# Channel means taken as products of centred tokens with rstd, ahead of the scaling, in a two-layer MetaFormer on eight cores

## The chip, the cores and the metric

The kernel runs on the 8 cores of one Trainium2 chip, one image of the batch on each core, with no exchange between them. Each core has TensorE (matrix products, PE), VectorE (DVE), ScalarE (ACT), GpSimd (POOL) and SyncE (SP, which only starts transfers here). The metric is the device time of the slowest core, in microseconds (us).

## The reference, cut to what matters

x is 128 channels by 256 pixels per image. Two layers follow, each with a token mixer and a mixture of eight experts:

```python
x = x + _L0_conv_ref(_ln_c(x), ...)          # deformable attention
t = _to_tokens(x); t = t + _L0_ffn_ref(_ln_t(t), ...)
x = _from_tokens(t, x)
x = x + _L1_conv_ref(_ln_c(x), alpha, beta)  # channel attention, the place of the change
t = _to_tokens(x); t = t + _L1_ffn_ref(_ln_t(t), ...)

def _ln_c(v, eps=1e-06):                     # over the channels, for each pixel
    m = jnp.mean(v, axis=1, keepdims=True); s = jnp.var(v, axis=1, keepdims=True)
    return (v - m) / jnp.sqrt(s + eps)

def _L1_conv_ref(x, alpha, beta):
    d = jnp.max(x, axis=(2, 3)); e = jnp.mean(x, axis=(2, 3))
    y = softmax(d[:, :, None] * d[:, None, :] + e[:, :, None] * e[:, None, :], axis=-1)
    f = alpha * jnp.einsum('bc,bcj->bj', d, y) + beta * jnp.einsum('bc,bcj->bj', e, y)
    return broadcast(f over the pixels)
```

So the channel attention needs, for each channel, the maximum d and the mean e over the 256 normalised pixels.

## The kernel before

The 256 pixels are two tiles of 128 tokens (`TT = 2`). A layer norm needs tokens on the partitions and channels along the row; the products with weights need channels on the partitions, so every norm is followed by two TensorE transposes. The order on each engine is written out by hand, and the engines meet only by semaphores. The program has four parts, one after the other on every engine: `attention()`, `experts(0)`, `channels()`, `experts(1)`. The change is in `channels()`.

All of these stand in `channels()`, m = 2 being the third layer norm:

- TensorE adds the last expert's product to the sum and turns it to tokens: `x2t`, tile 0 in PSUM bank `pA`, tile 1 in `pY[0]`. It then runs 7 dummy products of `keep_clock` (into `pH[1]`, which nobody reads).
- VectorE takes the mean and the variance of each token (`statistics`, lines 742 and 744, into `mv`), then in `normalise(2, x2t)` centres tile 1 (line 751, `xn[:, 1]`). GpSimd takes the root (line 1003, `rstd`, variance to the power -0.5, both tiles at once). After the root VectorE centres and scales tile 0 in one instruction (line 753) and ScalarE scales tile 1 (line 591).
- TensorE forms the mean of each channel, two products of `xn` with the column `per_pixel` (1/256), into column 128 of bank `pH[0]` (line 430), and then the two transposes of `xn` into `pB` (line 432).
- Mean branch: ScalarE copies the means into `de[:, 1]` (line 646), TensorE spreads them as a row (line 435), ScalarE forms `mean_part`, e times e (line 649).
- Maximum branch: VectorE takes the maximum over `pB` (line 839, `de[:, 0]`), TensorE spreads it as a row (line 437).
- VectorE joins the branches in `scores_c` (line 843), takes its maximum (line 844), ScalarE the exponential into `chp` (line 651), VectorE the weights `wde` (lines 849 and 850). TensorE adds the result to the tokens (`x3t`, line 445), and the fourth layer norm (m = 3) follows in the same way as the third, with its transposes on line 348. `experts(1)` starts from these.
- Beside that GpSimd splits off the low parts `wl` of the second layer's weights (line 993), three pieces between the two roots: two ahead of `wde` and one behind it.

Of the kernel before, what the change touches and what calls it, by code (L numbers as in the profile page):

```python
# [18 lines left out]
ALU = mybir.AluOpType  # L19
ACT = mybir.ActivationFunctionType  # L20
AX = mybir.AxisListType.X

P = 128
CORES, SIDE = 8, 16
PIX = SIDE * SIDE
TT = PIX // P
# [78 lines left out]
def metaformer(nc, x, xt, params, weights_in, out):  # L105
    ctx = ExitStack()
    with ctx:
        def sb(name, shape, dt=F32):
            return ctx.enter_context(nc.sbuf_tensor(name, shape, dt))

        def pb(name):
            return ctx.enter_context(nc.psum_tensor(name, [P, 512], F32))

        def sem(name):
            return ctx.enter_context(nc.semaphore(name))
# [6 lines left out]
        def col(name):  # L122
# [24 lines left out]
        mv = sb("mv", [P, TT, 2])  # L147
        rstd = sb("rstd", [P, TT])
        xn = sb("xn", [P, TT, P])
# [9 lines left out]
        tm = sb("tm", [P, 2, HEADS, POS])  # L159
        off_mask = sb("off_mask", [P, 2, HEADS])  # L160
        ones = sb("ones", [P, 1])
        per_pixel = sb("per_pixel", [P, 1])
        th = sb("th", [P, 2, GP])
        dist = sb("dist", [P, 3, GP])
        near = dist
# [14 lines left out]
        de = sb("de", [P, 2])  # L180
        ade = sb("ade", [P, 1])
        mean_part = sb("mean_part", [P, P])
        scores_c = sb("scores_c", [P, P])
        nmx = sb("nmx", [P, 1])
        chp = sb("chp", [P, P])
        zs = sb("zs", [P, 1])
        rz = sb("rz", [P, 1])
        wde = sb("wde", [P, 1])
# [24 lines left out]
        pH = [pb(f"pH{i}") for i in range(H_BANKS)]  # L213
# [15 lines left out]

        stats_done, var_done, root_done = sem("stats_done"), sem("var_done"), sem("root_done")  # L230
        mean0_done, r_row_mm, r_row_sb, q_s_done = sem("mean0_done"), sem("r_row_mm"), sem("r_row_sb"), sem("q_s_done")
        xn0_done, centred, xn1_done = sem("xn0_done"), sem("centred"), sem("xn1_done")

        xn0_mm, xn_s_done, xn_c_done = sem("xn0_mm"), sem("xn_s_done"), sem("xn_c_done")
        q_s_mm, q_mm, q_sb, qT_mm, qT_done = sem("q_s_mm"), sem("q_mm"), sem("q_sb"), sem("qT_mm"), sem("qT_done")
# [9 lines left out]
        x2t_mm, xnc_mm, max_done, mean_done = sem("x2t_mm"), sem("xnc_mm"), sem("max_done"), sem("mean_done")  # L245
        mean_mm, mean_row_mm, max_mm, mean_part_done = (sem("mean_mm"), sem("mean_row_mm"), sem("max_mm"),
                                                        sem("mean_part_done"))
# [21 lines left out]
        def tile(a, t):  # L269
            return a[:, t * P:(t + 1) * P]  # L270
# [65 lines left out]
        def _(pe):  # L336
            mm, transpose = nc.tensor.matmul, nc.tensor.transpose

            def keep_clock(n):

                for _ in range(n):
                    mm(pH[1][:], idle[:].to_broadcast([P, P]), idle[:].to_broadcast([P, 4 * P]), start=True, stop=True)  # L342
# [74 lines left out]
            def channels():  # L417

                pe.wait_ge(cb_sb, E // 2)
                pe.wait_ge(acc_most, 1)  # L420
                for t in range(TT):
                    mm(x2t[t], tile(acc, t), ident, start=True, stop=False)
                for t in range(TT):
                    pe.wait_ge(*((last0_done, 1), (prod_done, E))[t])
                    mm(x2t[t], tile(prod[:, (E - 1) % 2], t), ident, start=False, stop=True).then_inc(x2t_mm, 1)
                keep_clock(KEEP["norm"])

                for t in range(TT):
                    pe.wait_ge((xn0_done, xn1_done)[t], 3)
                    mm(pH[0][:, P:P + 1], xn[:, t], per_pixel[:], start=t == 0, stop=t == TT - 1).then_inc(mean_mm, 1)  # L430
                for t in range(TT):
                    transpose(tile(pB, t), xn[:, t], ident).then_inc(xnc_mm, 1)

                pe.wait_ge(mean_done, 1)
                transpose(pH[2][:, 0:P], de[:, 1:2].to_broadcast([P, P]), ident).then_inc(mean_row_mm, 1)
                pe.wait_ge(max_done, 1)
                transpose(pA[:, 0:P], de[:, 0:1].to_broadcast([P, P]), ident).then_inc(max_mm, 1)
                pe.wait_ge(moe_done, 1)
                for t in range(TT):
                    mm(x3t[t], tile(x_moe[0], t), ident, start=True, stop=False)  # L440
                keep_clock(KEEP["outer"])

                pe.wait_ge(wde_done, 1)
                for t in range(TT):
                    mm(x3t[t], wde[:].to_broadcast([P, P]), chp[:], start=False, stop=True).then_inc(x3t_mm, 1)
                mm(pY[0][:, 0:1], chp[:], wde[:], start=True, stop=True).then_inc(f_mm, 1)
                keep_clock(KEEP["norm"])
# [123 lines left out]
            attention()  # L571
            experts(0)
            channels()
            experts(1)


        @block.scalar
        def _(act):
            fn = nc.scalar.activation
# [3 lines left out]
            def load_table(f):  # L583

                fn(table_load[:, loads[0]:loads[0] + 1], half[:, 0:1], f)
                loads[0] += 1

            def normalise(m):
                act.wait_ge(centred, m)
                act.wait_ge(root_done, m + 1)  # L590
                fn(xn[:, 1], xn[:, 1], ACT.Copy, scale=rstd[:, 1:2]).then_inc(xn1_done, 1)

            def weights_hi(n):

# [4 lines left out]
            def attention():  # L599
# [38 lines left out]
                load_table(ACT.Gelu)  # L638
                weights_hi(HI_PIECES["x1t"])
                normalise(1)  # L640

            def channels():
                load_table(ACT.Exp)
                normalise(2)
                act.wait_ge(mean_mm, TT)
                fn(de[:, 1:2], pH[0][:, P:P + 1], ACT.Copy).then_inc(mean_done, 1)
                act.wait_ge(mean_done, 1)
                act.wait_ge(mean_row_mm, 1)
                fn(mean_part[:], pH[2][:, 0:P], ACT.Copy, scale=de[:, 1:2]).then_inc(mean_part_done, 1)
                act.wait_ge(nmx_done, 1)  # L650
                fn(chp[:], scores_c[:], ACT.Exp, bias=nmx[:], accum_out=zs[:]).then_inc(chexp_done, 1)
                load_table(ACT.Gelu)
                normalise(3)
# [57 lines left out]
            attention()  # L711
            experts(0)
            channels()
            experts(1)


        @block.vector
        def _(dve):
            tt, ts, stt, red = (nc.vector.tensor_tensor, nc.vector.tensor_scalar, nc.vector.scalar_tensor_tensor,
                                nc.vector.tensor_reduce)  # L720
# [27 lines left out]

            def normalise(m, src):
                dve.wait_ge(var_done, m + 1)  # L750
                ts(xn[:, 1], src[1], mv[:, 1, 0:1], None, ALU.subtract).then_inc(centred, 1)
                dve.wait_ge(root_done, m + 1)
                ts(xn[:, 0], src[0], mv[:, 0, 0:1], rstd[:, 0:1], ALU.subtract, ALU.mult).then_inc(xn0_done, 1)  # L753

            def attention():
# [70 lines left out]

                statistics(1, x1t)
                normalise(1, x1t)
                dve.wait_ge(par_in, 16)
                gates = par[:, COL["gate0"][0]:COL["gate1"][1]].rearrange("p (l e) -> p l e", l=2)  # L830
# [4 lines left out]
            def channels():  # L835
                statistics(2, x2t)
                normalise(2, x2t)
                dve.wait_ge(xnc_mm, TT)
                red(de[:, 0:1], pB[:, 0:PIX], AX, ALU.max).then_inc(max_done, 1)
                dve.wait_ge(max_done, 1)  # L840
                dve.wait_ge(max_mm, 1)
                dve.wait_ge(mean_part_done, 1)
                link(stt(scores_c[:], pA[:, 0:P], de[:, 0:1], mean_part[:], ALU.mult, ALU.add))
                red(nmx[:], scores_c[:], AX, ALU.max, negate=True).then_inc(nmx_done, 1)

                link(ts(ade[:], de[:, 0:1], col("alpha"), None, ALU.mult))
                link(stt(ade[:], de[:, 1:2], col("beta"), ade[:], ALU.mult, ALU.add))
                dve.wait_ge(chexp_done, 1)
                link(nc.vector.reciprocal(rz[:], zs[:]))
                tt(wde[:], ade[:], rz[:], ALU.mult).then_inc(wde_done, 1)  # L850
                statistics(3, x3t)
                normalise(3, x3t)
# [118 lines left out]

            nc.vector.memset(idle[:], 0.0).then_inc(idle_ready, 1)  # L972
            nc.vector.memset(ones[:], 1.0)
            nc.vector.memset(per_pixel[:], 1.0 / PIX)
            attention()
            experts(0)
            channels()
# [126 lines left out]
```

## Time and profile before

| | us |
|---|---|
| median of 3 runs | 86.03 (85.62 to 86.13) |
| the profiled execution | 85.87 |
| its span on the slowest core (core 1) | 84.1 |
| spans of the eight cores | 83.4 to 84.1 |
| TensorE busy | 75.6 (90% of the span) |
| VectorE, ScalarE, GpSimd busy | 60.5, 59.3, 52.9 |

The profiled execution's time holds 1.8 us beside the span. Times in the rows below count from the span's start on core 1. The mean granted TensorE clock is 0.994 to 1.000 of full speed on every core.

### The profile page before, as it was taken

The page shows a single profiled execution, that of the slowest core. Times are in us where ns is not written, and L with a number is a line of the kernel's source. Part 1 is how long each engine was busy: PE and PEld are TensorE (multiplying, and loading weights), DVE is VectorE, ACT ScalarE, POOL GpSimd, SP SyncE. Part 2 cuts the span into 40 slices and gives each one's busy share as a digit, 9 for nine tenths or more (in the row PEclk, how much of TensorE's full clock was granted, in tenths as well). Part 3 has the DMA queues.
Part 4 walks back from the last instruction along what each step waited for, and adds up shares of the span by engine and source line. Part 5 has one row for each costly group of instructions (what it writes and reads, how often), then busy time and mean ns, then how long its engine had stood idle before and what let it go on. Part 6 is the DMA issues. An engine that isn't in the chain of part 4 may idle for free.

```text
span 84.1 us, 1677 instructions; the slowest of 8 cores (83.4 to 84.1 us)
## 1 busy us (share of the span) xinstructions
PE 75.6 (90%) x541; PEld 62.3 (74%) x541; DVE 60.5 (72%) x177; ACT 59.3 (71%) x140; POOL 52.9 (63%) x61
## 2 busy tenths in 40 slices
PE   5986998799999999999999878789999999999940
PEld 2344356253999999999999644439999999999930
DVE  1154759866997745669998746548899899999790
ACT  4243996596899999999999123834997996876800
POOL 1030020569957999999969099695019999999300
PEclk9999999999999999999999999999999999999997
DMA  0418999999999999999999992520000094000001
GB/s 1 135 43 252 219 241 345 316 318 339 333 298 302 306 316 304 347 339 343 318 312 312 310 396 90 146 103 8 0 0 8 1 222 158 0 0 0 0 0 62
DMA packets 4920, 15.86 MB, mean 189 GB/s; under 512 B 552, under 2 KB 1200, under 8 KB 4912
## 3 DMA queue, kind: packets, MB, share of 16 engines
q1 hardware_dynamic: 3040, 9.58, 36.8%
q0 software_dynamic: 1584, 5.77, 22.9%
q10 hardware_dynamic: 288, 0.41, 1.8%
q8 instruction: 4, 0.07, 0.3%
q14 instruction: 4, 0.03, 0.1%
HBM read 15.62 MB, written 0.14 MB: 187 GB/s over the span
## 4 chain that ended last, share of the span: by engine, by line
PE 33%; POOL 23%; issue 17%; DMA 14%; DVE 6%; ACT 3%; SPq 1%; POOLq 0%; DVEq 0%
POOL wl L993 13%; DMA raw<-in_weights 11%; POOL wh L998 6%; PE pY L513 5%; PE pY L510 4%; PE pY L509 4%; PE pH L450 4%; PE pH L452 4%; PE pH L451 4%; DMA xt_in<-in_xt 4%; POOL rstd L1003 3%; POOL acc L1018 2%; ACT wh L597 1%; PE pH L342 1%; DVE xn L753 1%
## 5 line engine op out<-in xcount | busy, mean ns | idle before, releaser
L993 POOL TENSOR_TENSOR wl<-raw,wh 128x512 fp32r<-128x512 f32 x27 | 34.2, 1287 | 8.1 <-DVE comb L917 4.8
L673 ACT ACTIVATE pH<-pH,par 128x256 f32<-128x256 f32 x60 | 24.0, 450 | 3.3 <-PE pH L452 2.0
L929 DVE TENSOR_TENSOR hl<-pH,hh 128x512 fp32r<-128x512 f32 x30 | 20.4, 689 | 5.2 <-ACT hh L682 4.7
L509 PE MATMUL pY<-hh,wh 128*128 128x256 f32 x64 | 18.1, 283 | 0.0
L513 PE MATMUL pY<-hl,wh 128*128 128x256 f32 x64 | 18.1, 282 | 0.0
L510 PE MATMUL pY<-hh,wl 128*128 128x256 f32 x64 | 17.9, 279 | 0.0
L342 PE MATMUL pH<-idle 128*128 128x512 bf16 x57 | 16.4, 419 | 0.9 <-DVE idle L972 0.9
L450 PE MATMUL pH<-xh,wh 128*128 128x256 f32 x56 | 15.9, 284 | 0.0
L452 PE MATMUL pH<-xl,wh 128*128 128x256 f32 x56 | 15.7, 281 | 0.0
L451 PE MATMUL pH<-xh,wl 128*128 128x256 f32 x56 | 15.6, 279 | 0.0
L682 ACT ACTIVATE hh<-pH 128x512 fp32r<-128x512 f32 x19 | 11.4, 600 | 1.6
L513 PEld LDWEIGHTS pY<-hl,wh 128*128 128x128 f32 x64 | 12.0, 188 | 0.2
L510 PEld LDWEIGHTS pY<-hh,wl 128*128 128x128 f32 x64 | 12.1, 188 | 0.0
L509 PEld LDWEIGHTS pY<-hh,wh 128*128 128x128 f32 x64 | 12.0, 188 | 0.0
L342 PEld LDWEIGHTS pH<-idle 128*128 128x128 bf16 x57 | 6.2, 111 | 6.2 <-issue 1.9
L452 PEld LDWEIGHTS pH<-xl,wh 128*128 128x128 f32 x56 | 10.6, 189 | 0.0
L451 PEld LDWEIGHTS pH<-xh,wl 128*128 128x128 f32 x56 | 10.6, 189 | 0.0
L450 PEld LDWEIGHTS pH<-xh,wh 128*128 128x128 f32 x56 | 10.6, 189 | 0.0
L1018 POOL TENSOR_TENSOR acc<-acc,prod 128x256 f32<-128x256 f32 x10 | 7.4, 736 | 1.3 <-DVE prod L943 1.1
L927 DVE CAST hh<-pH 128x512 fp32r<-128x512 f32 x11 | 7.5, 685 | 0.8 <-ACT pH L673 0.7
L998 POOL DMA_DIRECT2D wh<-in_weights x11 | 6.1, 583 | 2.6 <-DVE att L817 2.6
L1003 POOL TENSOR_TENSOR rstd<-mv,half 128x2 f32<-128x2 f32 x4 | 2.9, 717 | 7.4 <-DVE mv L744 7.4
(221 smaller groups left out, 114.6 us busy)
## 6 DMA issues: line engine op xcount, KB each, us to landing
raw<-in_weights SPq DMA_DIRECT2D x16, 512.0 KB, 9.3
wh<-in_weights POOLq DMA_DIRECT2D x11, 512.0 KB, 16.0
cb<-comb_rows SPq DMA_DIRECT2D x2, 384.0 KB, 4.5
par<-in_params ACTq DMA_DIRECT2D x1, 249.5 KB, 6.8
par<-in_params ACTq DMA_DIRECT2D x1, 152.0 KB, 3.2
xt_in<-in_xt SPq DMA_DIRECT2D x1, 128.0 KB, 3.0
x_c<-in_x SPq DMA_DIRECT2D x1, 128.0 KB, 7.4
out<-x_moe SPq DMA_DIRECT2D x1, 128.0 KB, 1.7
```

The source lines that it names most:

```text
L342: mm(pH[1][:], idle[:].to_broadcast([P, P]), idle[:].to_broadcast([P, 4 * P]), start=True, stop=True)
L450: mm(bank, hi, mh, start=first, stop=False)
L451: mm(bank, lo, mh, start=False, stop=False)
L452: return mm(bank, hi, ml, start=False, stop=last)
L509: mm(y, hi, ring(hh, K)[:, part], start=j == 0, stop=False)
L510: mm(y, lo, ring(hh, K)[:, part], start=False, stop=False)
L513: last = mm(y, hi, ring(hl, K)[:, part], start=False, stop=j == J - 1)
L673: last = fn(one, one, ACT.Gelu, bias=col(f"b1_{n}")[:, t:t + 1])
L682: fn(ring(hh, K), unit_bank(u), ACT.Copy).then_inc(hi_act, 1)
L929: tt(ring(hl, K), unit, ring(hh, K).bitcast(F32), ALU.subtract).then_inc(lo_done, 1)
L993: tt(w_rows(wl, i), raw_rows(i), w_rows(wh, i).bitcast(F32), ALU.subtract).then_inc(w_lo["pool"], 1)
L998: nc.gpsimd.dma_start(flat(wh[e // E][:, e % E]), weights_in[e // E, e % E])\
```

## The change

Both tiles are centred by VectorE while GpSimd takes the root. The centred tiles go to two buffers that are used only later in the stage, tile 0 to `scores_c` and tile 1 to `chp` (together `xd`). The mean of a channel is now the product of the centred tile with `rstd` in place of the scaled tile with 1/256, and the factor 1/256 moves into ScalarE's copy. TensorE's two mean products wait for the root and the two centrings and no longer for the scaled tiles; the transposes behind them now wait for the scaled tiles themselves. Tile 0 is centred a second time, from PSUM, in the unchanged instruction that also scales it.

```diff
+        xd = [scores_c, chp]
...
-                for t in range(TT):
-                    pe.wait_ge((xn0_done, xn1_done)[t], 3)
-                    mm(pH[0][:, P:P + 1], xn[:, t], per_pixel[:], start=t == 0, stop=t == TT - 1).then_inc(mean_mm, 1)
-                for t in range(TT):
-                    transpose(tile(pB, t), xn[:, t], ident).then_inc(xnc_mm, 1)
+                pe.wait_ge(root_done, 3)
+                pe.wait_ge(centred, 2)
+                pe.wait_ge(xd0_done, 1)
+                for t in range(TT):
+                    mm(pH[0][:, P:P + 1], xd[t][:], rstd[:, t:t + 1], start=t == 0, stop=t == TT - 1).then_inc(mean_mm, 1)
+                for t in range(TT):
+                    pe.wait_ge((xn0_done, xn1_done)[t], 3)
+                    transpose(tile(pB, t), xn[:, t], ident).then_inc(xnc_mm, 1)
...
-                fn(xn[:, 1], xn[:, 1], ACT.Copy, scale=rstd[:, 1:2]).then_inc(xn1_done, 1)
+                fn(xn[:, 1], xd[1][:] if m == 2 else xn[:, 1], ACT.Copy, scale=rstd[:, 1:2]).then_inc(xn1_done, 1)
...
-                fn(de[:, 1:2], pH[0][:, P:P + 1], ACT.Copy).then_inc(mean_done, 1)
+                fn(de[:, 1:2], pH[0][:, P:P + 1], ACT.Copy, scale=1.0 / PIX).then_inc(mean_done, 1)
...
-                ts(xn[:, 1], src[1], mv[:, 1, 0:1], None, ALU.subtract).then_inc(centred, 1)
+                ts(xd[1][:] if m == 2 else xn[:, 1], src[1], mv[:, 1, 0:1], None, ALU.subtract).then_inc(centred, 1)
+                if m == 2:
+                    ts(xd[0][:], src[0], mv[:, 0, 0:1], None, ALU.subtract).then_inc(xd0_done, 1)
                 dve.wait_ge(root_done, m + 1)
                 ts(xn[:, 0], src[0], mv[:, 0, 0:1], rstd[:, 0:1], ALU.subtract, ALU.mult).then_inc(xn0_done, 1)
...
-            nc.vector.memset(per_pixel[:], 1.0 / PIX)
```

The order on TensorE from the dummy products behind `x2t` to the row of the maxima, before:

```order
L342 MATMUL pH<-idle 128x512 x7
L430 MATMUL pH<-per_pixel,xn 128x1 [waits xn0_done]
L430 MATMUL pH<-per_pixel,xn 128x1 [waits xn1_done]
L432 MATMUL pB<-par,xn 128x128 x2
L435 MATMUL pH<-par,de 128x128 [waits mean_done]
L437 MATMUL pA<-par,de 128x128 [waits max_done]
```

and now:

```order
L342 MATMUL pH<-idle 128x512 x7
L432 MATMUL pH<-rstd,scores_c 128x1 [waits xd0_done,centred,root_done]
L432 MATMUL pH<-rstd,chp 128x1
L435 MATMUL pB<-par,xn 128x128 [waits xn0_done]
L435 MATMUL pB<-par,xn 128x128 [waits xn1_done]
L438 MATMUL pH<-par,de 128x128 [waits mean_done]
L440 MATMUL pA<-par,de 128x128 [waits max_done]
```

The sequence of products is the same, with other operands in the two mean products; the waits on `xn0_done` and `xn1_done` have moved from them to the transposes. (Line numbers behind the edit are 2 to 5 higher, and `par` is the identity matrix here.)

The order on VectorE from the statistics of the third layer norm to `scores_c`, before:

```order
L742 BN_STATS bns<-pA 128x6 [waits x2t_mm]
L744 BN_AGGR mv<-bns 128x2 [waits stats_done]
L742 BN_STATS bns<-pY 128x6 [waits x2t_mm]
L744 BN_AGGR mv<-bns 128x2 [waits stats_done]
L751 TENSOR_SCALAR xn<-pY,mv 128x128 [waits var_done]
L753 TENSOR_SCALAR xn<-pA,mv,rstd 128x128 [waits root_done]
L839 TENSOR_REDUCE de<-pB 128x1 [waits xnc_mm]
L843 SCALAR_TENSOR_TENSOR scores_c<-pA,de,mean_part 128x128 [waits mean_part_done,max_mm,max_done]
```

and now:

```order
L745 BN_STATS bns<-pA 128x6 [waits x2t_mm]
L747 BN_AGGR mv<-bns 128x2 [waits stats_done]
L745 BN_STATS bns<-pY 128x6 [waits x2t_mm]
L747 BN_AGGR mv<-bns 128x2 [waits stats_done]
L754 TENSOR_SCALAR chp<-pY,mv 128x128 [waits var_done]
L756 TENSOR_SCALAR scores_c<-pA,mv 128x128
L758 TENSOR_SCALAR xn<-pA,mv,rstd 128x128 [waits root_done]
L844 TENSOR_REDUCE de<-pB 128x1 [waits xnc_mm]
L848 SCALAR_TENSOR_TENSOR scores_c<-pA,de,mean_part 128x128 [waits mean_part_done,max_mm,max_done]
```

One instruction is new, the centring of tile 0 into `scores_c` between the centring of tile 1 and the wait for the root.

## Rows read from the trace of the kernel before

**Rows 1.** The chain of waits, 48.5 to 56.5 us: start, us, what.

```profile
48.55 0.72 POOL rstd L1003
...
49.30 0.42 DVE xn L753
...
49.77 0.61 PE pH L430 x4
50.37 0.29 PE pB L432 x2
...
50.69 0.44 DVE de L839
...
51.17 0.34 PE pA L437
...
51.58 0.36 DVE scores_c L843
...
53.08 0.17 DVE wde L850
...
54.83 0.71 POOL rstd L1003
...
55.57 0.42 DVE xn L753
...
56.04 0.44 PE pB L348 x2
```

**Rows 2.** Timeline of TensorE: start, us, instruction, idle before and its releaser.

```profile
5.72 0.43 PE L358 MATMUL pY<-par,rstd 128*128 128x128 f32 x2 [0.24 <-POOL rstd L1003]
...
47.57 1.69 PE L342 MATMUL pH<-idle 128*128 128x512 bf16 x7
49.77 0.61 PE L430 MATMUL pH<-per_pixel,xn 128*128 128x1 f32 x4 [0.51 <-DVE xn L753]
50.23 0.42 PE L432 MATMUL pB<-par,xn 128*128 128x128 f32 x2
50.63 0.32 PE L435 MATMUL pH<-par,de 128*128 128x128 f32 x1
```

**Rows 3.** Timeline of VectorE.

```profile
46.37 0.61 DVE L964 SCALAR_TENSOR_TENSOR prod<-pY,par,cb 128x128 f32<-128x128 f32 x2
...
48.28 0.20 DVE L744 BATCH_NORM_AGGREGATE mv<-bns 128x2 f32<-128x9 f32 x1
48.51 0.35 DVE L751 TENSOR_SCALAR xn<-pY,mv 128x128 f32<-128x128 f32 x1
```

**Rows 4.** The instructions of line 964: lowest, median, highest ns.

```profile
L964 DVE SCALAR_TENSOR_TENSOR prod<-pY,par,cb x2: 343/347/351, 46.4 to 46.6; 128x128 f32<-128x128 f32 x2
```

**Rows 5.** Timeline of ScalarE.

```profile
49.36 0.40 ACT L591 ACTIVATE xn<-xn,rstd 128x128 f32<-128x128 f32 x1 [2.82 <-POOL rstd L1003]
50.41 0.17 ACT L646 ACTIVATE de<-pH 128x1 f32<-128x1 f32 x1 [0.65 <-PE pH L430]
51.05 0.37 ACT L649 ACTIVATE mean_part<-pH,de 128x128 f32<-128x128 f32 x1 [0.47 <-PE pH L435]
```

**Rows 6.** Timeline of GpSimd.

```profile
4.93 0.74 POOL L1003 TENSOR_TENSOR rstd<-mv,half 128x2 f32<-128x2 f32 x1 [4.09 <-DVE mv L744]
...
51.14 1.25 POOL L993 TENSOR_TENSOR wl<-raw,wh 128x512 fp32r<-128x512 f32 x1
53.32 1.26 POOL L993 TENSOR_TENSOR wl<-raw,wh 128x512 fp32r<-128x512 f32 x1 [0.93 <-DVE wde L850]
```

**Rows 7.** The roots of line 1003: lowest, median, highest ns.

```profile
L1003 POOL TENSOR_TENSOR rstd<-mv,half x4: 702/715/737, 4.9 to 54.8; 128x2 f32<-128x2 f32 x4
```

**Rows 8.** Waits in 57.0 to 84.1 us: us in total, times, longest.

```profile
POOL wl L993 <- DVE comb L917: 4.8, 1, 4.8
...
PEld pH L483 <- ACT xh L658: 0.5, 1, 0.5
```

**Rows 9.** Busy us of each engine, 57 to 81 us; granted clock, DMA share, GB/s.

```profile
core 1: us, PE busy (x) PEld busy (x) DVE busy (x) ACT busy (x) POOL busy (x), PEclk, DMA share, GB/s
...
57.00:81.00 24.00, 23.89 (x202) 23.56 (x202) 22.06 (x55) 18.30 (x45) 16.56 (x16) 1.00 0.13 35
```

More of the change, by code:

```diff
@@ L161, in metaformer @@
         ones = sb("ones", [P, 1])
-        per_pixel = sb("per_pixel", [P, 1])
         th = sb("th", [P, 2, GP])
@@ L231, in metaformer @@
         mean0_done, r_row_mm, r_row_sb, q_s_done = sem("mean0_done"), sem("r_row_mm"), sem("r_row_sb"), sem("q_s_done")
-        xn0_done, centred, xn1_done = sem("xn0_done"), sem("centred"), sem("xn1_done")
+        xn0_done, centred, xn1_done, xd0_done = sem("xn0_done"), sem("centred"), sem("xn1_done"), sem("xd0_done")
         xn0_mm, xn_s_done, xn_c_done = sem("xn0_mm"), sem("xn_s_done"), sem("xn_c_done")
```

## The prediction

> **What bounds the kernel now.** I read three views. The busy shares come first: TensorE is busy 75.6 us of the 84.1 us span, but dummy products are part of that, so the share alone does not say what a change in the middle of the program is worth. The chain of waits comes second [rows 1]. Between 48.5 and 56.5 us it passes through single instructions on one engine after another: root on GpSimd, scaling on VectorE, mean products and transposes on TensorE, maximum on VectorE, and so on to `wde` and the fourth layer norm. This stage is a string of latencies, and an engine's throughput does not matter in it. Whatever leaves the string shortens the stage, if no parallel branch is as long. The rest of the program comes third: from 57.0 to 81.0 us TensorE is busy 23.89 of 24.00 us [rows 9], and the only wait in its name there is the 0.5 us of a weight load behind `xh`, at the very start [rows 8]. So a stage that ends earlier moves the whole rest earlier by the same amount.
>
> The place of the change is in [rows 1, 2]. TensorE stands idle 0.51 us until VectorE's scaled tile 0 is there (49.30 + 0.42 = 49.72), starts the first mean product at 49.77, and only 0.46 us later, at 50.23, the first transpose. The transposes end at 50.65 and the maximum starts at 50.69. The 0.46 us of the mean products lie on the path of the maximum branch, which does not need them. The root was there at 49.26 (48.55 [rows 1] and the median of 0.715 [rows 7]).
>
> **The change, part by part.** The sum follows the maximum branch.
>
> 1. Mean products, moved ahead of the scaled tiles. They now start when root and centred tiles are there. How soon after a root TensorE can start shows at the first root: it ends at 4.93 + 0.74 = 5.67 [rows 6] and the product that waits for it starts at 5.72 [rows 2], 0.05 later. So they start at 49.26 + 0.05 = 49.31. Their number and shape are the same (one moving column, four records), so I take their 0.46 us to the next product unchanged: TensorE is through at 49.77. The dummy products ahead of them end at 47.57 + 1.69 = 49.26 [rows 2], in time. The products in 49.31 to 49.77 lie beside the scaling on VectorE (49.30 to 49.72) and on ScalarE (49.36 to 49.76 [rows 5]), and that is their cover: 0.46 us of work in a gap of 0.46.
> 2. Transposes. They wait for the scaled tiles, and by the present start of TensorE behind that scaling (49.77) and by its own being free (49.77) they start at 49.77. This is a tie, and the weak point: queueing behind the products may cost something. The nearest row for two transposes straight behind the same scaling is the fourth norm: scaling at 55.57, transposes 56.04 to 56.48, so 0.47 from the one start to the other and 0.44 for the pair [rows 1]. Here that gives 49.30 + 0.47 = 49.77, end 50.21, and the maximum 0.04 later at 50.25 in place of 50.69. The gain is **0.44 us**. The bounds of this term: 0.46 if the pair takes the 0.42 it has now, and 0.34 if the queue costs 0.10; a step of half the products (one tile, 0.23) late would leave 0.21. With the 0.07 of part 3 on top the low bound for the whole is 0.27. I take 0.44, since both ends of the tie come from rows of the same form.
> 3. The added centring of tile 0. It stands between the centring of tile 1 (48.51, 0.35 us) and the wait for the root. Nearest row: two VectorE instructions of 128x128 that read PSUM, back to back, 0.61 us for the pair [rows 3] at 0.347 us each [rows 4], so the second ends 0.26 after the first. Here: 48.51 + 0.61 = 49.12, ahead of the root's end at 49.26 by 0.14 us. It costs nothing, and what hides it is the root of 0.71 us. Queued behind it on VectorE is the scaling of tile 0, for which TensorE waits; without the cover it would cost its full step of 0.26 there. It can't gain, being work added. The lower bound of its cost is 0 (it ends before the root). The upper one takes both centrings in full and as long as the longest instruction of this size, the 0.42 of the scaling [rows 1]: 48.51 + 0.84 = 49.35, so the scaling starts at 49.37 and not 49.30, a cost of 0.07. Nearest is the row of the pair, hence 0.
>
> The Trainium skill ("VectorE: DVE Perf Modes", section "The DRAIN you can't avoid") says that a VectorE instruction does not start until the one before it has left the pipe. By that the centring would run 48.86 to 49.21 and the cover shrink from 0.14 to 0.05 us; the row of the pair (0.61 where two in full would be 0.70) shows the overlap instead, and the sum is the same by both.
>
> 4. The mean branch. It must not become the later one. The products end at 49.31 + 0.61 = 49.92, the 0.61 from [rows 2],; ScalarE is through with tile 1 at 49.76 and copies at 49.95 to 50.12 (0.03 behind the products and 0.17 long, as now [rows 5]). The factor 1/256 rides in the same instruction, at no cost by the scaled copies around it. TensorE's row of means starts 0.05 behind the copy at 50.17, as now (50.58 to 50.63 [rows 2]), ends at 50.49, and `mean_part` takes 0.37 from 50.53 to 50.90. The maximum branch: 50.25 + 0.44 = 50.69, row 50.73 to 51.07, with the lengths of [rows 1], `scores_c` at 51.14. The mean branch is 0.2 us ahead, so it is not the bound.
> 5. Shorter edits with one answer. The memset of `per_pixel` was issued in the first microsecond, while VectorE waits for its input: nothing. ScalarE's scaling of tile 1 reads another buffer of the same shape: nothing. The second use of `scores_c` and `chp` adds no wait, since their own writers come after the joint wait for `mean_part`, which follows the mean products. No DMA and no GpSimd instruction is added or moved.
> 6. What is late next. Everything to `wde` (now 53.08 + 0.17 = 53.25) waits only on this string and moves to 52.81. GpSimd's next piece waits for `wde`, and the two pieces ahead of it end at 51.14 + 1.25 = 52.39 [rows 6], 0.42 before the new `wde`. They do not move, and they still do not bind. The piece then runs 52.88 to 54.14, the fourth norm's variances come 0.44 earlier at about 54.32, and the root starts after both, as now. So the gain reaches the fourth norm whole. In the second expert part GpSimd is released by VectorE and by nothing else [rows 8], hence it moves along.
>
> Sum against the profiled execution: 85.87 - 0.44 = 85.43 us, its span 84.1 to 83.7. That execution lies 0.16 under the median 86.03; from the median it would be 85.59. I take **85.5**, between them, half a per cent under before.
>
> **The rivals.**
>
> *A: the products block the transposes.* The tie of part 2 goes wrong: the three waits ahead of the first product and its weight load take longer than the one wait of the first root. For it: no cover is left over there. Against it: the weight loads run beside products. A delay of 0.2 to 0.4 leaves a gain of 0.04 to 0.24, 85.63 to 85.83 us from the profiled time; the middle is 85.7.
>
> *B: the root is held up by the centrings; the kernel is slower.* VectorE and GpSimd hold each other off, the root starts when both centrings are over, at 49.12 in place of 48.55. That is +0.57 on everything behind it, against a gain of 0.44: 85.87 + 0.13 = 86.0 us on the profiled execution, 86.16 from the median. It decides from a hold of 0.44 us on. Against it: the root now runs from 48.55 beside the centring of 48.51 to 48.86 [rows 1, 3], and lasts as long as all four do, 0.702 to 0.737 us [rows 7]. The Trainium skill ("SBUF — State Buffer", section "Who interferes with whom") says that VectorE's `tensor_scalar` in a two-port mode keeps GpSimd out altogether; by that the root waits as in this rival. The same section exempts an instruction with one SBUF input outside those modes, and these read PSUM. The trace of before agrees with the exemption.
>
> *C: the gain is absorbed behind the stage.* Something timed from elsewhere, a weight piece or a transfer of the second layer, binds as soon as the stage ends earlier. For it: GpSimd's pieces ahead of `wde` keep their time. Against it: they have 0.42 us left, and TensorE has 0.11 us of idle time in all from 57 to 81 us [rows 9]. Price: the gain, 85.9 to 86.0 us.
>
> *D: the edit does not do what it says.* The first product still waits for something that comes no earlier than the scaling. The order on TensorE shows only the root and the two centrings as its waits, so this would need the added centring to end after 49.7, 0.6 later than worked out. The time would be that of before.
>
> **How the numbers follow.** My forecast, a gain of 0.27 to 0.46, has 0.80; A 0.08, B 0.04, C 0.04, D 0.04. A measurement of this kernel can tell about 1%, 0.86 us, from no change. The three runs of before spread over 0.51 us, so the same kernel's median can lie 0.25 off. The low end is 85.43 less 0.3, 85.1. The high end takes in A and C and most of D: 86.1. A gain of 0.44 would be read as over 0.86 only with such a spread on both sides, 0.05; slower by over 1% is further than B reaches, 0.03 for what I have not thought of; within 1% has 0.92.
>
> **What would show it.** In the profile after, the mean products start 0.05 us behind the root's end, in place of 0.51 (of root end 49.26 to 49.77), and read `scores_c` and `chp`. The centring of tile 0 starts about 0.26 behind that of tile 1 and ends ahead of the root. The root lasts 0.70 to 0.74 and starts right behind the variances. The transposes start 0.47 behind the start of tile 0's scaling, like those of the fourth norm. From the root's end to the maximum's start there are 0.99 us in place of 1.43, and the chain still takes the maximum branch. From `wde` to the end nothing changes in length. The prediction is wrong if the transposes start more than 0.1 later than that, if the chain turns to the mean branch, or if GpSimd binds ahead of the fourth root.

## The result and the profile after

| | median us | runs |
|---|---|---|
| before | 86.05 (85.62 to 87.06) | 20 |
| changed | 85.71 (85.33 to 87.77) | 20 |

The ratio is 0.996, 95% interval 0.9941 to 0.9979: faster by 0.34 us, interval 0.18 to 0.51 us. Every ratio here is taken over the undisturbed (fast) runs alone, so the 87.77 is not in it. The profiled execution of the changed kernel took 85.67 us, its span is 83.9 us on core 7, the cores lie between 83.4 and 83.9.

The chain of waits of the changed kernel from the third root on (start, us, what); it answers to [rows 1]:

```profile
48.20 0.72 POOL rstd L1007
48.93 0.04 issue
48.97 0.61 PE pH L432 x4
49.58 0.29 PE pB L435 x2
...
49.90 0.44 DVE de L844
...
50.38 0.34 PE pA L440
...
50.79 0.36 DVE scores_c L848
...
51.46 0.13 DVE ade L851
...
51.62 0.46 DVE ade L852
...
52.10 0.17 DVE rz L854
...
52.30 0.17 DVE wde L855
...
54.05 0.71 POOL rstd L1007
...
54.79 0.42 DVE xn L758
...
55.26 0.44 PE pB L348 x2
```

The scaling of tile 0 has left the stretch between root and maximum. From the root's start to the maximum's start it is 49.90 - 48.20 = 1.70 us, against 50.69 - 48.55 = 2.14 in [rows 1]. From the third to the fourth root it is 5.85, against 6.28. Over the eight cores the medians are 1.69 against 2.13 and 5.85 against 6.28, and no core is more than 0.02 off its median. The stage gained 0.43 us.

TensorE and VectorE in their timelines on core 7, answering to [rows 2, 3]:

```profile
47.22 1.69 PE L342 MATMUL pH<-idle 128*128 128x512 bf16 x7
48.97 0.38 PE L432 MATMUL pH<-rstd,scores_c 128*128 128x1 f32 x2
49.22 0.36 PE L432 MATMUL pH<-rstd,chp 128*128 128x1 f32 x2
49.44 0.42 PE L435 MATMUL pB<-par,xn 128*128 128x128 f32 x2
49.84 0.32 PE L438 MATMUL pH<-par,de 128*128 128x128 f32 x1
...
80.27 0.28 PE L516 MATMUL pY<-hl,wh 128*128 128x256 f32 x1
```

```profile
48.16 0.35 DVE L754 TENSOR_SCALAR chp<-pY,mv 128x128 f32<-128x128 f32 x1
48.43 0.34 DVE L756 TENSOR_SCALAR scores_c<-pA,mv 128x128 f32<-128x128 f32 x1
48.95 0.41 DVE L758 TENSOR_SCALAR xn<-pA,mv,rstd 128x128 f32<-128x128 f32 x1 [0.18 <-POOL rstd L1007]
```

The mean products start 0.06 us behind the root's end (48.91), the transposes 0.47 behind the first of them, when tile 0 is scaled (48.95 + 0.41 = 49.36). The added centring ends at 48.77, 0.14 ahead of the root's end.

The last of these rows of TensorE is its last product, and here the profile shows something that the stage does not explain. Counted from the transposes of the fourth norm (55.26) it starts 25.01 us later. In the kernel before the same stretch is 80.61 - 56.04 = 24.57, with the last product's row here, and the transposes in [rows 1]:

```profile
80.61 0.28 PE L513 MATMUL pY<-hl,wh 128*128 128x256 f32 x1
```

The median over the cores is 24.86 after (24.81 to 25.03) against 24.56 before (24.55 to 24.67). It is neither a wait nor the clock: from 57 to 79 us TensorE is busy for all 22.00 us on every core of both kernels, at a granted clock of 1.00, and gets through 187 to 190 recorded products before and 186 to 188 after. So the stage gave 0.43 us and the expert part behind it took 0.30 back, in one profiled execution each. The edit changes nothing in that part, except where its buffers lie: `per_pixel` is gone, buffer and memset. In the built programs every buffer starts at a multiple of 32 bytes, so everything allocated behind it moved down by 32 bytes. Among these are `hh` and `hl`, the hidden activations, TensorE's moving operands in half of the expert products (the moving operand is the one that streams past the weights).

The first expert part, which lies between the second and the third root, changed as well, though no experiment below was made for it. On core 7 the two roots now start 48.20 - 18.59 = 29.61 us apart; on core 1 of the kernel before it was 48.55 - 18.79 = 29.76. The medians over the cores are 29.61 (29.60 to 29.62) against 29.78 (29.76 to 29.80), so this part gained 0.17. Just behind the second root VectorE used to stand idle for 0.31 us, and the profile names nothing that it waited for ("issue"). That idle time is gone. First before, on core 1, then the changed kernel, on core 7:

```profile
18.79 0.72 POOL L1003 TENSOR_TENSOR rstd<-mv,half 128x2 f32<-128x2 f32 x1 [0.56 <-DVE mv L744]
...
20.07 0.18 DVE L832 TENSOR_TENSOR gate_parts<-par,gate_parts 128x16 fp32r<-128x16 f32 x1
20.55 0.69 DVE L735 TENSOR_TENSOR wl<-raw,wh 128x512 fp32r<-128x512 f32 x1 [0.31 <-issue]
```

```profile
18.59 0.72 POOL L1007 TENSOR_TENSOR rstd<-mv,half 128x2 f32<-128x2 f32 x1 [0.56 <-DVE mv L747]
...
19.87 0.18 DVE L837 TENSOR_TENSOR gate_parts<-par,gate_parts 128x16 fp32r<-128x16 f32 x1
19.97 0.68 DVE L738 TENSOR_TENSOR wl<-raw,wh 128x512 fp32r<-128x512 f32 x1
```

### The profile page after: what moved, and what is told of

The parts are those of the page before. It is cut to its first block, busy times and chain, and to the rows that moved or that the text cites. A ratio compares the mean times of both kernels' runs of the same rounds, so it can differ in the third digit from the quotient of the medians.

```text
span 83.9 us, 1678 instructions; the slowest of 8 cores (83.4 to 83.9 us)
## 1 busy us (share of the span) xinstructions
PE 76.5 (91%) x541; PEld 63.4 (76%) x541; DVE 60.8 (72%) x177; ACT 59.8 (71%) x140; POOL 52.9 (63%) x61
## 4 chain that ended last, share of the span: by engine, by line
PE 38%; POOL 24%; issue 18%; DVE 12%; DMA 3%; ACT 1%; POOLq 0%; DVEq 0%; ACTq 0%
POOL wl L997 13%; POOL wh L1002 6%; PE pY L516 5%; PE pY L512 5%; PE pY L513 4%; PE pH L453 4%; PE pH L455 4%; PE pH L454 4%; POOL rstd L1007 3%; DMA xt_in<-in_xt 3%; PE pH L342 2%; POOL acc L1022 2%; DVE bns L745 1%; PE pA L368 1%; PE pY L358 1%
## 5 line engine op out<-in xcount | busy, mean ns | idle before, releaser
L948 DVE SCALAR_TENSOR_TENSOR prod<-pY,par,cb 128x256 f32<-128x256 f32 x15 | 7.2, 477 | 1.1 <-PE pY L516 1.0
```

## The experiments

"The stretch" below is the time from the start of the fourth norm's transposes to the start of TensorE's last product, median of the eight cores of the profiled execution. "Root to maximum" runs from the start of the third root to the start of the maximum.

**b_again**, the kernel before once more. No edit.

> The kernel before, unchanged, profiled again. In the two profiles, transposes of the fourth norm to TensorE's last product took 24.55 to 24.67 us on the cores of before and 24.81 to 25.03 after. Theory E (that difference belongs to the execution and not to the kernel): this run can lie anywhere in 24.5 to 25.0 on all its cores. Theory L (it belongs to the kernel, by the 32 bytes by which the buffers behind per_pixel moved): 24.55 to 24.67 again. From the third root's start to the start of the maximum both theories say 2.13.

Measured: 24.57 us (one core 24.84, the rest 24.54 to 24.61), root to maximum 2.13. The short stretch came back.

**b_shift**, the placement alone:

```diff
-        per_pixel = sb("per_pixel", [P, 1])
         th = sb("th", [P, 2, GP])
...
         prod = sb("prod", [P, 2, PIX])
+        per_pixel = sb("per_pixel", [P, 1])
```

> The kernel before with the buffer per_pixel allocated last, so that every buffer behind its old place, hh, hl, cb and prod among them, moves down by 32 bytes, as in the changed kernel; nothing else is changed. Theory L (placement slows the second expert part): fourth norm's transposes to the last product 24.8 to 25.0 us, ratio to before about 1.003. Theory E: ratio 1.000, the stretch anywhere in 24.5 to 25.0. Root to maximum 2.13 by both.

Measured: stretch 24.84 us (24.80 to 24.88), root to maximum 2.13, ratio 1.0029, interval 1.0014 to 1.0043. Moving the buffers makes the old kernel slower by 0.25 us (0.12 to 0.37), with the instructions the same. Theory L holds and theory E falls. The ends of the stretch in the trace of this kernel, on core 7:

```profile
55.52 0.44 PE L348 MATMUL pB<-par,xn 128*128 128x128 f32 x2 [0.36 <-DVE xn L753]
...
80.40 0.28 PE L513 MATMUL pY<-hl,wh 128*128 128x256 f32 x1
```

**a_keep**, the change without the move:

```diff
         ones = sb("ones", [P, 1])
+        per_pixel = sb("per_pixel", [P, 1])
...
             nc.vector.memset(ones[:], 1.0)
+            nc.vector.memset(per_pixel[:], 1.0 / PIX)
```

> The changed kernel with the unused buffer per_pixel and its memset kept, so that all buffers lie where they lay before. Theory L: fourth norm's transposes to the last product 24.55 to 24.67 us and a ratio of 0.993 (0.43 of stage, plus the 0.28 of the expert part). Theory E: ratio as the changed kernel's, 0.995 to 0.997. Root to maximum 1.69 by both.

Measured: stretch 24.55 us (24.55 to 24.61), root to maximum 1.69, ratio 0.9946, interval 0.9926 to 0.9966. This is the mechanism that I predicted with its full worth: the ratio takes 0.46 us off the 85.87 of the kernel before. The intervals of the two ratios, 0.9946 and 0.996, overlap; what the changed kernel gains and loses beside the mechanism rests on the traces and on b_shift.

**b_swap**, the old products, only behind the transposes:

```diff
                 for t in range(TT):
                     pe.wait_ge((xn0_done, xn1_done)[t], 3)
-                    mm(pH[0][:, P:P + 1], xn[:, t], per_pixel[:], start=t == 0, stop=t == TT - 1).then_inc(mean_mm, 1)
-                for t in range(TT):
                     transpose(tile(pB, t), xn[:, t], ident).then_inc(xnc_mm, 1)
+                for t in range(TT):
+                    mm(pH[0][:, P:P + 1], xn[:, t], per_pixel[:], start=t == 0, stop=t == TT - 1).then_inc(mean_mm, 1)
```

> The kernel before with only the order on TensorE changed: the two transposes first, then the two mean products of the scaled tiles with 1/256; no centring added. It tells whether taking the products off the maximum branch by order alone would do. My theory (mean branch then binds): maximum starts 1.70 behind the root's start as in the changed kernel, but the mean products run 1.44 to 2.05 behind it, the copy ends at 2.25, the row at 2.65, mean_part at 3.05, against 2.53 for the row of maxima: scores_c starts at about 3.1 in place of 3.03, and the ratio is 1.000 to 1.001. The rival (only the maximum branch counts): scores_c starts at 2.6, ratio 0.995 to 0.996.

Measured: root to maximum 1.69, but third to fourth root 6.42 us in place of 6.28, ratio 1.0005 (0.9985 to 1.0024). The chain of waits of this kernel turns to the mean branch:

```profile
48.94 0.42 DVE xn L753
49.36 0.04 issue
49.41 0.44 PE pB L430 x2
49.84 0.35 PE pH L432 x4
50.20 0.02 issue
50.22 0.18 ACT de L646
50.40 0.04 issue
50.45 0.34 PE pH L435
...
50.87 0.38 ACT mean_part L649
...
51.37 0.36 DVE scores_c L843
```

`scores_c` starts 51.37 - 48.19 = 3.18 us behind the root's start, where before it was 3.03 [rows 1] and in the changed kernel is 2.59. Order alone gives the same early maximum and no gain at all. What the change brings is that the products come before the scaling, so that neither branch pays for them.

**k_small, k_hh, k_plus, k_hl, k_all**: which address counts. All are the changed kernel with spare bytes (`pad = sb("pad", [P, 8])`, 32 bytes for each partition) at one place; k_plus, k_hl and k_all also keep `per_pixel`.

```diff
# k_small: pad ahead of hh, per_pixel gone
+        pad = sb("pad", [P, 8])
         hh = sb("hh", [P, H_RING, 2 * PIX], F32R)
# k_hh: pad behind hh, per_pixel gone
         hh = sb("hh", [P, H_RING, 2 * PIX], F32R)
+        pad = sb("pad", [P, 8])
# k_plus: pad ahead of hh, per_pixel kept
# k_hl: pad behind hh, per_pixel kept
# k_all: pad ahead of raw, per_pixel kept
+        pad = sb("pad", [P, 8])
         raw = sb("raw", [P, RAW, 2 * HID])
```

> The changed kernel with 32 spare bytes ahead of the buffer hh: hh, hl, cb and prod lie where they lay before, and only the buffers between the old place of per_pixel and hh stay 32 bytes lower. If the address of hh or of what follows slows the second expert part, the stretch from the fourth norm's transposes to TensorE's last product is 24.6 us; if one of the buffers ahead of hh does it, 24.85.

> The same with the 32 spare bytes behind hh: hh alone of the large buffers stays 32 bytes lower, hl, cb and prod lie where they lay before. TensorE reads hh in two of three output products and hl in one. Theory H (hh's address does it): 24.8 to 24.85 us. Theory HL (each in its share): about 24.75. Theory C (hl, cb or prod do it): 24.6.

> The changed kernel with per_pixel kept and 32 spare bytes ahead of hh: hh, hl, cb and prod lie 32 bytes higher than before, where in the changed kernel they lay 32 lower. If the position within 64 bytes counts (hh started at byte 32 of 64 before and starts at byte 0 both 32 lower and 32 higher), the stretch is 24.85 us. If the distance to the old place in one direction counts, or another boundary, 24.6 or something else.

> The changed kernel with per_pixel kept and 32 spare bytes between hh and hl: hh lies where it lay before, hl, cb and prod 32 bytes higher, so hl starts at byte 0 of 64. If only hh's start counts, fourth norm's transposes to the last product take 24.6 us; if hl's counts as well, between 24.6 and 24.85, about 24.7 by its share of one output product in three.

> The changed kernel with per_pixel kept and 32 spare bytes ahead of raw: the weights, xh, xl, hh, hl and all else lie 32 bytes higher, so TensorE's operands all start at byte 0 of 64 where before they all started at byte 32. Theory R (the operands must agree with each other): 24.6 us. Theory A (hh must start at byte 32 of 64): 24.85 or more.

Measured, with the start of each buffer in the built program given as its byte within 64. "Roots" is the time from the second to the third root, median of the cores, in which the first expert part lies; "memset" says whether `per_pixel` and its memset are in the kernel.

| kernel | weights, xh, xl | hh | hl | cb, prod | stretch us (cores) | memset | roots us |
|---|---|---|---|---|---|---|---|
| before, b_again | 32 | 32 | 32 | 32 | 24.56, 24.57 | yes | 29.78, 29.77 |
| a_keep | 32 | 32 | 32 | 32 | 24.55 (24.55 to 24.61) | yes | 29.77 |
| k_small | 32 | 32 | 32 | 32 | 24.57 (24.54 to 24.64) | no | 29.52 |
| k_all | 0 | 0 | 0 | 0 | 24.57 (24.55 to 24.58) | yes | 29.80 |
| changed | 32 | 0 | 0 | 0 | 24.86 (24.81 to 25.03) | no | 29.61 |
| b_shift | 32 | 0 | 0 | 0 | 24.84 (24.80 to 24.88) | yes | 29.87 |
| k_hh | 32 | 0 | 32 | 32 | 24.84 (24.83 to 24.85) | no | 29.63 |
| k_plus | 32 | 0 | 0 | 0 | 24.91 (24.86 to 24.92) | yes | 29.88 |
| k_hl | 32 | 32 | 0 | 0 | 24.91 (24.89 to 24.92) | yes | 29.93 |

k_small clears the small buffers between `per_pixel` and `hh`: they lie 32 bytes lower there and the stretch is fast. k_hh shows that `hh` alone is enough to make it slow, k_plus that the direction of the move does not matter. k_all decides between the two theories that were left: with `hh` and `hl` at byte 0, as in the changed kernel, but the weights, `xh` and `xl` at byte 0 too, the stretch is fast. Theory A falls, and theory R fits every row: what counts is that TensorE's operands agree in their place within 64 bytes. With which operand `hh` and `hl` must agree is not separated, since the weights, `xh` and `xl` moved together in k_all, and so did all other buffers behind `raw`. The ends of the stretch for k_hh and then for k_all, both on core 5:

```profile
55.43 0.44 PE L349 MATMUL pB<-par,xn 128*128 128x128 f32 x2 [0.36 <-DVE xn L759]
...
80.26 0.28 PE L517 MATMUL pY<-hl,wh 128*128 128x256 f32 x1
```

```profile
55.59 0.44 PE L350 MATMUL pB<-par,xn 128*128 128x128 f32 x2 [0.36 <-DVE xn L760]
...
80.16 0.28 PE L518 MATMUL pY<-hl,wh 128*128 128x256 f32 x1
```

80.26 - 55.43 = 24.83 and 80.16 - 55.59 = 24.57. k_hl came out at 24.91 where I had worked out 24.7 at the most likely. Together with k_hh it speaks against a cost in proportion to the products that read the moved buffer. k_hl also moves `cb` and `prod`, which other engines use, so `hl` is not shown to be the cause there as `hh` is in k_hh. (One core of the profiled execution of k_hl was 3.3 us late at the third norm already, which is why its time of 88.83 says nothing on this.)

The last two columns are about the first expert part. At the same placement, the kernels without `per_pixel` and its memset are about 0.25 us shorter there: 29.52 against 29.77 to 29.80 where the operands agree, 29.61 and 29.63 against 29.87 to 29.93 where they do not. VectorE's 0.31 us of idle time behind the second root is in every kernel with the memset, b_shift with its moved buffers included, and in none without it. Why a memset of the first microsecond, or the buffer itself, brings idle time at 20 us was not found out. The placement costs this part 0.1 us more.

With these terms the traces of one kernel fit the times of all. The changed kernel: 0.43 from the stage and 0.17 net from the first expert part, less 0.30, is 0.30 of gain, where 0.34 was timed (0.18 to 0.51). a_keep: 0.43 from the stage and 0.02 beside it, against 0.46. b_shift: a loss of 0.09 + 0.28 = 0.37 against 0.25 (0.12 to 0.37).

**a_more**, two more centrings ahead of the real one:

```diff
                 if m == 2:
+                    for spare in (q, qT):
+                        ts(spare[:, 0:P], src[0], mv[:, 0, 0:1], None, ALU.subtract)
                     ts(xd[0][:], src[0], mv[:, 0, 0:1], None, ALU.subtract).then_inc(xd0_done, 1)
```

> The changed kernel with two more centrings of tile 0 from PSUM into unused buffers, ahead of the real one. My theory (cover of 0.14 to 0.18 us behind the root, step 0.26 each): the real centring ends 0.52 later, 1.10 us behind the root's start, the root itself still lasts 0.70 to 0.74, and the maximum starts 2.0 to 2.1 behind the root's start in place of 1.69: 0.52 less the cover of 0.14 to 0.18, so +0.34 to +0.38. Rival B (VectorE's reads hold GpSimd off): the root lasts longer than 0.74.

Measured: root to maximum 2.12, so +0.43 and not +0.34 to +0.38. The timelines of TensorE and VectorE around it, on core 1:

```profile
49.13 0.35 PE L432 MATMUL pH<-rstd,scores_c 128*128 128x1 f32 x2 [0.52 <-DVE scores_c L758]
```

```profile
47.86 0.35 DVE L754 TENSOR_SCALAR chp<-pY,mv 128x128 f32<-128x128 f32 x1
48.12 0.34 DVE L757 TENSOR_SCALAR q<-pA,mv 128x128 f32<-128x128 f32 x1
48.38 0.34 DVE L757 TENSOR_SCALAR qT<-pA,mv 128x128 f32<-128x128 f32 x1
48.64 0.34 DVE L758 TENSOR_SCALAR scores_c<-pA,mv 128x128 f32<-128x128 f32 x1
```

The step is 0.26 us per centring, as priced, and the four roots still take 0.700 to 0.736 us with one of them beside four centrings from PSUM: rival B falls. The real centring ends at 48.98, but the products start 0.15 behind it, where they start 0.06 behind a root. That difference of 0.09 covers what the sum lacks, and what it comes from stays open. The run shows that the cover is thin: 0.14 us of the root were left behind the one added centring, and with three the gain of the stage is gone.

**best and best_pieces**. best is the kernel of k_small, timed. best_pieces has this edit on top:

```diff
-POOL_LO = dict(softmax=1, acc=1, norm2=2, chexp=1, norm3=2)
+POOL_LO = dict(softmax=1, acc=1, norm2=1, chexp=1, norm3=3)
```

> The changed kernel with 32 spare bytes ahead of hh, the kernel of k_small, now timed: the stage's 0.43 us without the 0.28 that the moved hh costs. Expected ratio to before 0.9945 to 0.996, like the changed kernel with per_pixel kept (0.9946).

> The same with one of GpSimd's two weight pieces ahead of wde moved behind the fourth root. In every profile of the changed kernel VectorE's second ade instruction, which has two inputs in SBUF, takes 0.46 us and ends just behind GpSimd's second piece, against 0.22 in the kernel before, where the piece was over. Theory P (GpSimd's piece holds it): it takes 0.22 here, and as the exponential is awaited anyway the third to the fourth root shortens by 0.01 to 0.02 at most; ratio unchanged against the kernel of k_small. Rival (it is long for another reason, as reading scaled means): 0.46 again.

Measured: best 85.38 us against 85.93, ratio 0.9941 (0.9908 to 0.9975); best_pieces 85.30, ratio 0.9941 (0.9907 to 0.9975). Third to fourth root is 5.85 in best and 5.83 in best_pieces, on all cores within 0.01. The two `ade` instructions of best_pieces, then GpSimd's piece ahead of them, on core 1:

```profile
51.49 0.21 DVE L852 TENSOR_SCALAR ade<-de,par 128x1 f32<-128x1 f32 x1
51.74 0.22 DVE L853 SCALAR_TENSOR_TENSOR ade<-de,par,ade 128x1 f32<-128x1 f32 x1
```

```profile
49.69 1.25 POOL L998 TENSOR_TENSOR wl<-raw,wh 128x512 fp32r<-128x512 f32 x1
```

With the second piece moved, `ade` takes 0.22 us again, and its rival falls. Theory P holds, and it is worth 0.02 us here. best is at least as good as the changed kernel; their intervals overlap, and only the traces separate them. By the table best should gain 0.26 + 0.43 = 0.69 us, since it has neither the memset nor the slow placement; the 0.51 timed has an interval of 0.21 to 0.79, which can't tell it from a_keep's.

## Why the prediction was right or wrong

- The bound. That the stage is a string of latencies, and that the rest moves with it, held: third to fourth root shortened by 0.43 and the start of the fourth norm's transposes with it.
- Part 1 (products 0.05 behind the root) held at 0.06. Part 2, the tie: the transposes start 49.44 - 48.95 = 0.49 behind the start of tile 0's scaling, 0.47 was forecast; queueing cost 0.02 and rival A does not occur. The term of 0.44 measured 0.43 to 0.44.
- Part 3 (centring hidden by the root) held: it starts 0.27 behind the first, forecast 0.26, and ends 0.14 ahead of the root's end, as forecast. The root took 0.71. The row of two instructions back to back was the right price. The rule of the Trainium skill that I set beside it ("VectorE: DVE Perf Modes", section "The DRAIN you can't avoid") would have left 0.05; I quoted it without its exception, for the same section adds that a next instruction that is not held starts earlier. The trace agrees with the exception: 0.27 us from start to start, at 0.35 each.
- Part 4 (mean branch 0.2 ahead) held: the chain takes the maximum branch in the changed kernel. b_swap shows what happens when it does not hold.
- Part 5 missed, twice and in both directions. I put the removal of `per_pixel` at nothing, with an eye on the work of the memset alone. The buffer's removal moved `hh` and `hl`, which cost 0.25 us as b_shift times it and 0.37 in its trace (0.28 in the second expert part, 0.09 in the first). With `per_pixel` and its memset gone, the first expert part also became about 0.25 us shorter, as VectorE's 0.31 us of idle time went. So a term of 0 stood for one of about +0.3 to +0.4 and one of -0.25.
- Part 6 missed in one detail. I said that GpSimd's two pieces ahead of `wde` end 0.42 early and do not bind. They do not hold `wde`, but with the stage shorter the second `ade` fell under the second piece: 0.46 us in place of 0.22, ending at 52.07 where the piece ends at 49.58 + 2.47 = 52.05 (core 7, the row below). It sits beside ScalarE's exponential, so it cost 0.02 (best_pieces).

```profile
49.58 2.47 POOL L997 TENSOR_TENSOR wl<-raw,wh 128x512 fp32r<-128x512 f32 x2
```

- "From `wde` to the end nothing changes in length" was wrong by the 0.30 us of part 5. It is nearest to rival C, but by another mechanism: the profile names no wait on a weight piece or a transfer, TensorE's products themselves come more slowly.
- Range and chances: 85.71 lies in 85.1 to 86.1, and the ratio of 0.996 within 1%. The stage's 0.43 was foreseen with its mechanism. That the total came out near the forecast is luck on top of it: about 0.4 us of cost and 0.25 of gain, neither foreseen, cancel in large part.

## What to carry to other kernels

A product with a per-row factor can often take the factor as its small operand, and then run beside the scaling instead of behind it; check that the other branch at the join does not inherit the cost, as it did with order alone. Removing even a 4-byte buffer moved all that was allocated behind it, so compare the addresses of TensorE's operands before and after an edit, and keep them at the same place within 64 bytes. When a part changes in length although no instruction in it changed, re-run the old kernel with only the new placement. Compare the parts ahead of the edit too: here a setup instruction dropped in passing was worth 0.25 us in a part far from the edit.

## What was not expected of the hardware

- TensorE's back-to-back products with 256 columns of 32 bits took longer when `hh`, `hl` or both started at another place within 64 bytes than the weights, `xh` and `xl`: the stretch with all operands at one place was 24.55 to 24.57 us, both at byte 32 and at byte 0, and 24.84 to 24.91 us when `hh`, or `hl` with `cb` and `prod`, was 32 bytes off. It is a loss of 1.1 to 1.4% of that stretch. The records show no wait for it, but a slower succession: from one product's start to the next the mean over the cores of the changed kernel, longer steps than 150 ns left out, is 118.0 ns behind a product that reads `hh` or `hl`, against 115.2 before, and 119.1 against 118.1 behind one that reads `xh` or `xl`. Why the latter are slowed as well was not found out.
- VectorE stood idle for 0.31 us at 20 us, with no wait that the profile names, and did so only in the kernels that have one memset more in the first microsecond; with it went 0.25 us of the first expert part. The cause is open.
- A small VectorE instruction with two inputs in SBUF (128x1) was held until GpSimd's running instruction, which reads SBUF, had ended: 0.46 us in place of 0.22, in every profile of the changed kernel in which the two met, and 0.22 with GpSimd's piece away. The centrings, with their tensor input in PSUM, ran beside GpSimd's root with neither slowed. The Trainium skill ("SBUF — State Buffer", section "Who interferes with whom") says that a VectorE instruction with two SBUF inputs contends with a GpSimd instruction that reads SBUF, and that one with at most one such input, outside the two-port modes, does not. The trace agrees on both.
